# Two adj-GNN and mixture-of-experts layers on eight cores: layer 1's tokens packed into eight full blocks

## The chip, the cores and the metric

One Trainium2 chip, all 8 cores, one launch. Each core takes 8 of the 64 graphs (128 tokens of 128 features each), with no exchange between cores. The metric is the device time of the slowest core, in microseconds.

## The reference

All in float32; `ln` is a layer norm without scale. Four residual updates:

```
x += gnn0(ln(x))    # h = (1+eps)*x + adj @ x ; relu(h @ W1 + b1) @ W2 + b2      (W1 128x256)
x += moe0(ln(x))    # 8 experts, top 2 of x @ Wg + bg, unweighted: gelu(x @ W1[e] + b1[e]) @ W2[e] + b2[e]  (hidden 256)
x += gnn1(ln(x))    # touches only tokens 0 to 24 of each graph (5 overlapping node groups, normalized
                    # graph convolutions 128 -> 256 -> 128, fused with softmax(fusion_w))
x += moe1(ln(x))    # 8 experts, top 2, weighted by their softmax: gelu(x @ w1[e] + b1[e]) @ w2[e] + b2[e]  (hidden 128)
```

Tokens 25 to 127 of a graph ("rest", 103 of them) don't depend on gnn1; only the first 25 ("core") wait for it. Experts are applied to all tokens (dense) and masked by the weights.

## The kernel before

Constants (lines 13 to 57): `B = 8` graphs a core, `CORE = 25`, `REST = 103`, `PACK = 4` graphs to a pack, `PACKS = 2`. Tokens are stored turned round, rest in partitions 0 to 102 and core in 103 to 127.

**The expert loop.** `STEPS` (lines 34 to 36) is a list of 48 steps of one expert on one group of blocks: kind 0 is layer 0's experts for each of three groups of graphs, `SIZES = (2, 2, 4)` (steps 0 to 23); kind 1 is layer 1's experts on the rest tokens of a pack of 4 graphs, 4 blocks of 103 tokens each (steps 24 to 31 and 32 to 39); kind 2 is layer 1's experts on the core tokens of 4 graphs packed into one block of 100 rows, two such blocks (steps 40 to 47). So layer 1 sees ten blocks. `ROWS` (line 42) holds the rows of a block by kind.

For each step TensorE does `z_mm` (lines 735 to 752): the hidden layer, three fp32r matmuls (high and low parts of weights and tokens) over all tokens of the group as moving columns (256, 512, 412 or 200), twice in layer 0 (`HALVES`). ScalarE applies gelu (`gelu`, line 364) into a ring of 8 `hid`. `y_mm` (line 754), two steps later (`LAG = 2`), multiplies each block of `hid` as stationary operand with the second weights, 128 fp32 columns. One fp32 matmul is two MATMUL instructions in the profile. VectorE accumulates one more step later (`acc`, line 500): x2, out_r or out_c += y * weight of the expert, one SCALAR_TENSOR_TENSOR (line 515) a block. Rings: 3 `z` banks, 2 `y` banks (`y_mm` of step i waits for `acc` of step i-2).

**What runs beside the loop.** Everything else (layer norms, gnn0, routing, gnn1, splitting weights) is cut into named steps. `PE_PLACES`, `ACT_PLACES`, `DVE_PLACES` and `POOL_PLACES` (lines 68 to 120) give, for each engine, the order and the place: `("xt1", 0, 21, 1)` is step `xt1` of group 0 in loop round 21, slot 1; round -1 is ahead of the loop. `run_beside` (line 127) issues them. On TensorE slot 0 comes behind the `z` of the round's first half and ahead of its `y`, slot 1 behind that `y`, 2 and 3 likewise for the second half; on VectorE slots 0 and 1 follow the first half of the accumulate, 2 and 3 the second. Each engine runs its own list strictly in order, with semaphores between engines. The names that matter here, for layer norm k (0: gnn0, 1: moe0, 2: gnn1, 3: rest tokens for moe1, 4: core tokens for moe1): `stats{k}` (VectorE `norm_stats`, line 537, then GpSimd `rstd_pow`, line 449), `norm{k}` (`norm_apply`, line 558); for gnn0 `eye` (adj + (1+eps) I, line 566), `agg0`, `hid0`, `hid0_end`, `x1`; for an expert input `xt` (transposes on TensorE, `xt_hi` on ScalarE, `xt_lo` on VectorE), `score` (router logits; `pick` on VectorE, line 593), `rows` (weights transposed), `b2mix` and `b2add` (the experts' second bias by the weights); for gnn1 `block`, `block_scale`, `block_turn`, `block_tok`, `agg1`, `hid1`, `supp_t`, `supp`, `conv`, `fuse`, `x3c`; `split` cuts a piece of the first weights into high and low part.

`warm` (line 910) is a filler of bf16 matmuls (`WARM`, line 52: 14, 10, 4, 5, 4, 6, 6, 6 of them) on TensorE in gaps. `warm` 0 waits for nothing but a memset, `warm` 1 for the first `x_in`, `warm` 2 for the first `rstd`.

**Transfers.** SP issues all of them in one order (lines 323 to 357): group 0's `x` and `adj`, `gnn0`, group 1's, weight pieces 0, 6 and 1, group 2's, the rest of the weights and constants. Then for each group of layer 0, once its last accumulate is done, the core rows of each graph go from `x2` to their 25 rows of the packed block `x2c` (line 348). Outputs are `out_rest` (103 x 8 x 128) and `out_core` (100 x 2 x 128); the latter is the last thing stored.

Of the kernel before, what the change touches and what calls it, by code (L numbers as in the profile page):

```python
# [1038 lines left out]
```

## Time and profile before

| | |
|---|---|
| median of 3 runs | 135.81 us (135.72 to 139.01) |
| the profiled execution | 136.45 us |
| its span (slowest core, core 1) | 134.7 us |
| spans of the 8 cores | 132.7 to 134.7 us |
| busy: TensorE, VectorE, ScalarE, GpSimd | 124.0, 92.2, 52.9, 21.1 us |

All times below are from this one execution; its span runs from the first to the last instruction of a core. Times "at" are microseconds from the start of the span, on core 1 where no other is named. A row's duration of a group ("x8") runs from the first start to the last end, so the last instruction's own latency is in it.

### The profile page before, as it was taken

To read this page: it belongs to the slowest core of one execution; us is meant where nothing else is said; L and a number is where in the kernel's file an instruction comes from. 1 tells how busy PE (TensorE), PEld (TensorE's weight loads), DVE (VectorE), ACT (ScalarE), POOL (GpSimd) and SP (SyncE) were. 2 spreads that over 40 slices of the span, in tenths; PEclk is the share of its full clock that TensorE was granted. 3 is DMA by queue.
4 is the path that set the end of the run, shared out by engine and by line. 5 is a ranking of instruction groups with operands and counts; after the bars stand their busy time and mean duration, and the time that the engine had idled before them with its cause. 6 is when DMAs were issued, how large, how long until landed. Compare 5 with 4: busy or idle time off the path is not lost.

```text
span 134.7 us, 2583 instructions; the slowest of 8 cores (132.7 to 134.7 us)
## 1 busy us (share of the span) xinstructions
PE 124.0 (92%) x891; PEld 109.4 (81%) x891; DVE 92.2 (68%) x384; ACT 52.9 (39%) x106; POOL 21.1 (16%) x29
## 2 busy tenths in 40 slices
PE   6995998999999999999999999999999999988820
PEld 4673796869999998898969999698997999886810
DVE  0626589968967753766566386799998379988830
ACT  4042436563646654645425423216040433332400
POOL 2235023060300000015111030025110002220000
PEclk9999599999999999999999999999999999999996
DMA  4899999300000000000000000000000000000010
GB/s 109 172 298 297 305 353 312 110 0 0 5 0 2 8 5 0 0 6 4 5 0 0 0 0 0 7 13 0 2 0 5 0 12 26 25 5 2 22 47 24
DMA packets 4186, 7.34 MB, mean 55 GB/s; under 512 B 436, under 2 KB 2016, under 8 KB 4046
## 3 DMA queue, kind: packets, MB, share of 16 engines
q1 hardware_dynamic: 4030, 7.09, 17.4%
q10 hardware_dynamic: 144, 0.10, 0.4%
q8 instruction: 7, 0.11, 0.3%
q14 instruction: 5, 0.04, 0.1%
HBM read 6.56 MB, written 0.52 MB: 53 GB/s over the span
## 4 chain that ended last, share of the span: by engine, by line
PE 81%; DVE 6%; DMA 5%; issue 2%; ACT 1%; SPq 1%; POOL 1%; DVEq 0%
PE y L772 34%; PE z L750 8%; PE z L752 8%; PE z L751 8%; DMA x_in<-in_x 5%; PE pb L795 2%; PE y L919 2%; PE pa L844 2%; PE pc L885 2%; DVE out_c L515 1%; PE pb L802 1%; PE pb L844 1%; PE pc L802 1%; PE pc L876 1%; PE pb L876 1%
## 5 line engine op out<-in xcount | busy, mean ns | idle before, releaser
L772 PE MATMUL y<-stage,hid 128*128 128x128 f32 (+2 forms) x416 | 59.1, 277 | 0.5 <-DVE out_c L515 0.5
L772 PEld LDWEIGHTS y<-stage,hid 128*128 128x128 f32 (+2 forms) x416 | 52.6, 182 | 6.6 <-issue 4.1
L371 ACT ACTIVATE hid<-z,tiny 128x256 f32<-128x256 f32 (+3 forms) x72 | 38.3, 543 | 36.2 <-PE z L752 36.1
L515 DVE SCALAR_TENSOR_TENSOR x<-y,chosen,x 128x128 f32<-128x128 f32 x64 | 19.3, 345 | 15.4 <-PE y L772 14.8
L750 PE MATMUL z<-xt_hi,w_hi 128*128 128x256 f32 (+3 forms) x72 | 29.1, 404 | 0.0
L752 PE MATMUL z<-xt_hi,w_lo 128*128 128x256 f32 (+3 forms) x72 | 23.0, 320 | 0.0
L751 PE MATMUL z<-xt_lo,w_hi 128*128 128x256 f32 (+3 forms) x72 | 23.0, 320 | 0.0
L515 DVE SCALAR_TENSOR_TENSOR out_r<-y,share,out_r 103x128 f32<-103x128 f32 x64 | 18.0, 343 | 3.4 <-PE y L772 2.5
L453 POOL TENSOR_TENSOR rstd<-var_eps,pow_half 128x2 f32<-128x2 f32 (+4 forms) x11 | 9.0, 815 | 71.4 <-DVE var_eps L556 71.4
L752 PEld LDWEIGHTS z<-xt_hi,w_lo 128*128 128x128 f32 x72 | 13.6, 188 | 0.7
L750 PEld LDWEIGHTS z<-xt_hi,w_hi 128*128 128x128 f32 x72 | 13.8, 191 | 0.5 <-issue 0.3
L751 PEld LDWEIGHTS z<-xt_lo,w_hi 128*128 128x128 f32 x72 | 13.8, 192 | 0.1
L919 PE MATMUL y<-warm 128*128 128x256 bf16 x55 | 9.9, 346 | 1.1 <-DVE warm L720 1.1
L919 PEld LDWEIGHTS y<-warm 128*128 128x128 bf16 x55 | 6.6, 123 | 3.3 <-DVE warm L720 1.1
L515 DVE SCALAR_TENSOR_TENSOR out_c<-y,share,out_c 100x128 f32<-100x128 f32 x16 | 4.7, 345 | 1.1 <-PE y L772 0.7
L562 DVE TENSOR_SCALAR normed<-x,mean_var,rstd 128x128 f32<-128x128 f32 (+1 forms) x16 | 4.5, 340 | 0.8 <-POOL rstd L453 0.8
L551 DVE BATCH_NORM_STATS2 stats<-x_in 128x6 f32<-128x128 f32 x8 | 1.8, 282 | 4.7 <-DMA x_in<-in_x 4.7
L472 POOL TENSOR_TENSOR power<-pow_base,exponent 103x4 f32<-103x4 f32 (+1 forms) x3 | 2.7, 909 | 14.9 <-DVE exponent L612 14.9
L688 DVE TENSOR_TENSOR w_lo<-stage,w_hi 128x512 fp32r<-128x512 f32 x6 | 4.1, 686 | 0.9 <-ACT w_hi L362 0.9
L362 ACT ACTIVATE xt_hi<-pa 128x412 fp32r<-128x412 f32 (+1 forms) x3 | 1.4, 470 | 7.7 <-PE pa L815 7.7
L362 ACT ACTIVATE w_hi<-stage 128x512 fp32r<-128x512 f32 x6 | 3.7, 621 | 0.9 <-DMA stage<-in_e_w 0.9
L795 PE MATMUL pb<-agg_t,gnn 128*128 128x256 f32 (+1 forms) x8 | 3.9, 572 | 0.1
(166 smaller groups left out, 133.4 us busy)
## 6 DMA issues: line engine op xcount, KB each, us to landing
stage<-in_e_w SPq DMA_DIRECT2D x12, 256.0 KB, 9.1
late_in<-in_late SPq DMA_DIRECT2D x1, 1408.0 KB, 12.9
out_rest<-out_r SPq DMA_DIRECT2D x2, 206.0 KB
gnn<-in_gnn SPq DMA_DIRECT2D x1, 320.0 KB, 5.5
x_in<-in_x SPq DMA_DIRECT2D x2, 128.0 KB, 4.5
adj<-in_adj SPq DMA_DIRECT2D x2, 128.0 KB, 4.4
x_in<-in_x SPq DMA_DIRECT2D x1, 256.0 KB, 8.8
adj<-in_adj SPq DMA_DIRECT2D x1, 256.0 KB, 9.0
```

Source lines behind the costliest of these rows:

```text
L362: return nc.scalar.activation(dst, src, ACT.Copy)
L371: nc.scalar.activation(hid[:, q % HID_RING, 0:w], z[q % Z_RING][:, 0:w], ACT.Gelu, bias=bias)\
L453: nc.gpsimd.tensor_tensor(rstd[k][0:r, at], var_eps[k][0:r, at], pow_half[0:r, 0:at.stop - at.start], ALU.pow)\
L515: last = V.scalar_tensor_tensor(out=dst[0:r, b, :], in0=y[i % Y_RING][0:r, j * P:(j + 1) * P], scalar=weights_of[kind][0:r, b, e:e + 1], i ...
L562: last = V.tensor_scalar(normed[k][0:r, b, :], src[0:r, b, :], mean_var[k][0:r, b, 0:1], rstd[k][0:r, b:b + 1], ALU.subtract, ALU.mult)
L688: V.tensor_tensor(w_lo[:, at], stage[:, i, :], w_hi[:, at].bitcast(F32), ALU.subtract)\
L750: mm(dst, w_hi[:, cols], xt_hi[kind][:, span], start=True, stop=False)
L751: mm(dst, w_hi[:, cols], xt_lo[kind][:, span], start=False, stop=False)
L752: mm(dst, w_lo[:, cols], xt_hi[kind][:, span], start=False, stop=True).then_inc(s["z_ready"], 1)
L772: last = mm(y[i % Y_RING][0:r, j * P:(j + 1) * P], hid[:, q % HID_RING, j * r:(j + 1) * r], stage[:, piece, at:at + P], start=(c == 0), st ...
L795: mm(hid0_bank(n, c)[:, 0:g], g0_w1[:, c * P:(c + 1) * P], agg0_t[:, 0:g], start=True, stop=True)\
L919: mm(y[1][:, 0:2 * P], warm[:, 0:P], warm[:, :], start=True, stop=True)
```

## The change

- **Full blocks.** Layer 1's rest tokens of a pack of 4 graphs are 4 x 103 = 412. Graph 0 of a pack becomes the donor: its 103 rest tokens are handed out, 25 each to the 3 other graphs (the takers), which fills their 103 rest rows to 128, and the remaining 3 go to the packed core block, which has 103 rows filled then. So a pack is 3 blocks of 128 for kind 1 (`TAKERS`, `FULL`), and kind 2 works on all 128 rows of its two blocks. `ROWS` is gone; every block is 128 rows and every operation runs over 128 partitions (the 25 last rows of a packed block hold nothing that is used). An odd number of blocks is cut 1 and 2 by `part_blocks`.
- **Where the tokens come from.** New tensors `x_full` and `x_core`. In the last expert of layer 0 the accumulate of a taker is two instructions, partitions 0 to 102 into `x_full` and 96 to 127 into `x_core`. The donor's stays one, into `x2`, and SP moves its rows by 4 transfers: 3 into `x_full`, 1 into `x2c`. `stats3` waits for them and for the accumulate; for pack 0 it waits for the first half of step 15 only. `b2add0` must come before the last expert.
- **Groups** of layer 0 are 2, 4, 2 graphs in place of 2, 2, 4. Group 1's loads, in the same place of the order, are 256 KB each in place of 128 KB; group 2's are 128 KB.
- **Order.** All four lists of places are new. `warm` 1 stands behind `agg0` of group 0; `x1` of group 1 behind `xt0` of group 0; `score0` of group 0 and `warm` 6 behind the first `z` in place of ahead of it; on VectorE `stats0` of group 2 ahead of `stats1` of group 0, `norm0` and `eye` of group 2 ahead of `xt0` of group 0, and `b2add2` in round 42 in place of 46. The counts in `WARM` are the same.
- **Outputs** are 128 x 6 x 128 and 128 x 2 x 128; the host puts tokens back in their places (`tokens`).

```diff
-SIZES = (2, 2, 4)
+SIZES = (2, 4, 2)
+TAKERS = PACK - 1
+FULL = PACKS * TAKERS
+CORE_FROM = REST // 32 * 32
-BLOCKS = ([g for g in SIZES], [PACK] * PACKS, [PACKS])
-ROWS = (P, REST, PACKED)
+BLOCKS = ([g for g in SIZES], [TAKERS] * PACKS, [PACKS])
 PE_PLACES = [
-    ("warm", 0, -1, 0), ("warm", 1, -1, 0), ("agg0", 0, -1, 0), ("warm", 2, -1, 0), ("hid0", 0, -1, 0),
-    ("hid0_end", 0, -1, 0), ("warm", 3, -1, 0), ("x1", 0, -1, 0), ("agg0", 1, -1, 0), ("hid0", 1, -1, 0),
-    ("hid0_end", 1, -1, 0), ("warm", 4, -1, 0), ("x1", 1, -1, 0), ("xt0", 0, -1, 0), ("warm", 5, -1, 0),
-    ("warm", 6, -1, 0), ("score0", 0, -1, 0), ("warm", 7, 0, 2), ("rows0", 0, 1, 2), ("b2mix0", 0, 1, 3),
+    ("warm", 0, -1, 0), ("agg0", 0, -1, 0), ("warm", 1, -1, 0), ("hid0", 0, -1, 0), ("hid0_end", 0, -1, 0),
+    ("warm", 2, -1, 0), ("warm", 3, -1, 0), ("x1", 0, -1, 0), ("agg0", 1, -1, 0), ("warm", 4, -1, 0),
+    ("hid0", 1, -1, 0), ("hid0_end", 1, -1, 0), ("warm", 5, -1, 0), ("xt0", 0, -1, 0), ("x1", 1, -1, 0),
+    ("score0", 0, 0, 2), ("warm", 6, 0, 3), ("warm", 7, 1, 3), ("agg0", 2, 2, 1), ("rows0", 0, 2, 2),
...
 DVE_PLACES = [
...
+    ("stats0", 0, -1, 0), ("eye", 0, -1, 0), ("norm0", 0, -1, 0), ("stats0", 1, -1, 0), ("eye", 1, -1, 0),
+    ("gate", 0, -1, 0), ("norm0", 1, -1, 0), ("x1", 0, -1, 0), ("stats0", 2, -1, 0), ("stats1", 0, -1, 0),
+    ("norm1", 0, -1, 0), ("split", 0, -1, 0), ("norm0", 2, -1, 0), ("eye", 2, -1, 0), ("xt0", 0, -1, 0),
+    ("split", 1, -1, 0), ("x1", 1, -1, 0), ("stats1", 1, -1, 0), ("score0", 0, -1, 0), ("norm1", 1, -1, 0),
+    ("split", 2, -1, 0), ("split", 3, 1, 3), ("xt0", 1, 3, 0), ("block", 0, 4, 1), ("score0", 1, 4, 2),
...
+def taker(b):
+    return b // PACK * TAKERS + b % PACK - 1
+def part_blocks(g, part):
+    return range(part * (g // 2), g if part else g // 2)
 def width(kind, n):
-    return BLOCKS[kind][n] * ROWS[kind]
+    return BLOCKS[kind][n] * P
...
             for n in range(GROUPS):
                 sp.wait_ge(s["acc_done"], 2 * L0_END[n])
-                sp.wait_ge(ex[0]["b2_done"], n + 1)
                 for b in range(FROM[n], FROM[n] + SIZES[n]):
-                    at = b % PACK * CORE
-                    sp.dma_start(x2c[at:at + CORE, b // PACK, :], x2[REST:P, b, :]).then_inc(x2c_loaded[b // PACK], 16)
+                    h, at = b // PACK, b % PACK * CORE
+                    core = x_core[REST:P, taker(b), :] if b % PACK else x2[REST:P, b, :]
+                    sp.dma_start(x2c[at:at + CORE, h, :], core).then_inc(x2c_loaded[h], 16)
+                for b in range(FROM[n], FROM[n] + SIZES[n]):
+                    if b % PACK:
+                        continue
+                    h = b // PACK
+                    for k in range(TAKERS):
+                        sp.dma_start(x_full[REST:P, h * TAKERS + k, :], x2[k * CORE:(k + 1) * CORE, b, :])\
+                            .then_inc(x_full_loaded[h], 16)
+                    sp.dma_start(x2c[PACKED:P, h, :], x2[TAKERS * CORE:REST, b, :]).then_inc(x2c_loaded[h], 16)
...
-                for j in range(part * (g // 2), (part + 1) * (g // 2)):
+                for j in part_blocks(g, part):
                     b = groups[kind][n].start + j
...
+                    if kind == 0 and e == E - 1 and b % PACK:
+                        add(x_full[0:REST, taker(b), :], slice(0, REST))
+                        last = add(x_core[CORE_FROM:P, taker(b), :], slice(CORE_FROM, P))
+                    else:
+                        last = add(dst[:, b, :], slice(0, P))
...
                 if k == 3:
-                    dve.wait_ge(s["acc_done"], 2 * L0_END[n + 1])
-                    dve.wait_ge(ex[0]["b2_done"], n + 2)
+                    dve.wait_ge(s["acc_done"], 2 * L0_END[n + 1] if n else 2 * L0_END[1] - 1)
+                    dve.wait_ge(x_full_loaded[n], 16 * TAKERS)
```

## Rows read from the trace of the kernel before

**Rows 1.** The page, parts 1 and 4: busy time, and the chain that ended last

```profile
PE 124.0 (92%) x891; PEld 109.4 (81%) x891; DVE 92.2 (68%) x384; ACT 52.9 (39%) x106; POOL 21.1 (16%) x29
...
PE 81%; DVE 6%; DMA 5%; issue 2%; ACT 1%; SPq 1%; POOL 1%; DVEq 0%
```

**Rows 2.** The cores: span and mean granted clock

```profile
core 0: 132.7 us, clock 0.989
core 1: 134.7 us, clock 0.979
```

**Rows 3.** Windows, core 1: length, busy time of each engine, clock, DMA share, GB/s

```profile
84.95:104.02 19.07, 19.03 (x130) 15.96 (x130) 18.23 (x78) 5.38 (x11) 3.80 (x4) 1.00 0.02 5
...
117.86:129.55 11.69, 9.63 (x77) 8.37 (x76) 10.17 (x46) 3.66 (x9) 0.70 (x1) 1.00 0.04 12
18.50:53.03 34.53, 33.79 (x273) 31.38 (x273) 25.57 (x110) 19.28 (x43) 5.37 (x5) 1.00 0.18 62
```

**Rows 4.** Timeline of TensorE, core 1: start, length, line, tiles, shapes, count

```profile
1.06 5.20 PE L919 MATMUL y<-warm 128*128 128x256 bf16 x24 [1.06 <-DVE warm L720]
6.25 0.71 PE L785 MATMUL pa<-adj,normed 128*128 128x128 f32 x4
...
18.50 0.36 PE L750 MATMUL z<-xt_hi,w_hi 128*128 128x256 f32 x1
...
27.52 0.36 PE L750 MATMUL z<-xt_hi,w_hi 128*128 128x256 f32 x1
```

**Rows 5.** Timeline of TensorE, core 0: the first matmul of step 0

```profile
16.50 0.36 PE L750 MATMUL z<-xt_hi,w_hi 128*128 128x256 f32 x1
```

**Rows 6.** Windows, core 1, of the prologue (columns as in rows 3)

```profile
10.00:15.00 5.00, 3.40 (x15) 2.20 (x13) 3.44 (x12) 1.92 (x5) 1.84 (x3) 0.79 0.99 314
...
13.00:14.00 1.00, 1.00 (x4) 0.74 (x3) 0.57 (x3) 0.35 (x1) 0.39 (x1) 0.50 1.08 352
```

**Rows 7.** Timeline of VectorE, core 1: input statistics of groups 1 and 2

```profile
8.48 0.49 DVE L551 BATCH_NORM_STATS2 stats<-x_in 128x6 f32<-128x128 f32 x2 [2.28 <-DMA x_in<-in_x]
...
20.45 0.86 DVE L551 BATCH_NORM_STATS2 stats<-x_in 128x6 f32<-128x128 f32 x4
```

**Rows 8.** DMA issues on the page; the tile view of x2c (durations in ns)

```profile
x_in<-in_x SPq DMA_DIRECT2D x1, 256.0 KB, 8.8
...
L348 SPq DMA_DIRECT2D x2c<-x x8: 664/669/836, 43.2 to 88.2; - x8
```

**Rows 9.** TensorE, core 1: timeline of z at 256 and 412 columns; one piece of the chain

```profile
38.29 0.37 PE L750 MATMUL z<-xt_hi,w_hi 128*128 128x256 f32 x1
...
38.73 0.60 PE L851 MATMUL pa<-tiny,block_row 128*128 128x128 f32 x4
...
112.70 0.44 PE L750 MATMUL z<-xt_hi,w_hi 128*128 128x412 f32 x1
...
113.35 1.04 PE L772 MATMUL y<-stage,hid 128*103 128x128 f32 x8
...
113.51 0.87 PE y L772 x8
```

**Rows 10.** VectorE, core 1: timeline; and the accumulates by form

```profile
96.08 0.23 DVE L606 TENSOR_REDUCE score<-pa 103x32 f32<-103x64 f32 x1
...
99.14 0.60 DVE L515 SCALAR_TENSOR_TENSOR out_r<-y,share,out_r 103x128 f32<-103x128 f32 x2
...
121.20 2.15 DVE L515 SCALAR_TENSOR_TENSOR out_r<-y,share,out_r 103x128 f32<-103x128 f32 x8
...
L515 DVE SCALAR_TENSOR_TENSOR out_r<-y,share,out_r 103x128 f32<-103x128 f32 x64 | 18.0, 343 | 3.4 <-PE y L772 2.5 <-DVE out_r L515 0.7
```

**Rows 11.** Timelines of TensorE and SP, core 1: the last waits and the last store

```profile
121.34 0.25 PE L835 MATMUL pb<-tiny,share 100*16 100x100 f32 x1 [0.53 <-DVE share L638]
...
127.66 1.17 PE L772 MATMUL y<-stage,hid 128*100 128x128 f32 x8 [0.48 <-DVE out_c L515]
...
129.58 0.29 SPq L355 DMA_DIRECT2D out_core<-out_c  x1
```

More of the change, by code:

```diff
@@ L220, in program @@
         normed = [sb(f"normed{k}", [P, b, P]) for k, b in enumerate(blocks)]
-        ln_rows = (P, P, PACKED, REST, PACKED)
-        ln_source = (x_in, x1, x2c, x2, x3c)
+        ln_source = (x_in, x1, x2c, x_full, x3c)
         ln_groups = ([gs(n) for n in range(GROUPS)], [gs(n) for n in range(GROUPS)],
@@ L289, in program @@
         x2c_loaded = [sem(f"x2c_loaded{m}") for m in range(PACKS)]
+        x_full_loaded = [sem(f"x_full_loaded{m}") for m in range(PACKS)]
         stored = [sem(f"stored{n}") for n in range(PACKS + 1)]
@@ L394, in n_at @@
                 at = groups[k][n]
-                return slice(at.start * ROWS[k], at.stop * ROWS[k])
+                return slice(at.start * P, at.stop * P)
             def rows_copy(k, n):
@@ L632, in pick @@
                 link = chain(dve, ex[k]["soft_step"], n * 4)
-                link(V.tensor_tensor(second[k][0:r, at, :], chosen[k][0:r, at, :], wide(power[k][0:r, at], 2, E), ALU.mult),
+                link(V.tensor_tensor(second[k][:, at, :], chosen[k][:, at, :], wide(power[k][:, at], 2, E), ALU.mult),
                      wait=False)
-                link(V.tensor_scalar(total[k][0:r, at], power[k][0:r, at], 1.0, 1e-12, ALU.add, ALU.max))
-                link(V.tensor_tensor(picked[k][0:r, at, :], second[k][0:r, at, :], first[k][0:r, at, :], ALU.max), wait=False)
-                link(V.reciprocal(per_total[k][0:r, at], total[k][0:r, at]))
-                V.tensor_tensor(share[k][0:r, at, :], picked[k][0:r, at, :], wide(per_total[k][0:r, at], 2, E), ALU.mult)\
+                link(V.tensor_scalar(total[k][:, at], power[k][:, at], 1.0, 1e-12, ALU.add, ALU.max))
+                link(V.tensor_tensor(picked[k][:, at, :], second[k][:, at, :], first[k][:, at, :], ALU.max), wait=False)
+                link(V.reciprocal(per_total[k][:, at], total[k][:, at]))
+                V.tensor_tensor(share[k][:, at, :], picked[k][:, at, :], wide(per_total[k][:, at], 2, E), ALU.mult)\
                     .then_inc(ex[k]["rows"], 1)
@@ L642, in x3c_add @@
                 dve.wait_ge(s["fuse_ps"], 1)
[L643 removed]
+                V.tensor_tensor(flat(x3c[:, :, :]), pb[:, 0:PACKS * P], flat(x2c[:, :, :]), ALU.add)\
                     .then_inc(s["x3c_done"], 1)
@@ L747, in z_mm @@
                 at, cols = groups[kind][n], slice(chunk * P, (chunk + 1) * P)
-                span = slice(at.start * ROWS[kind], at.stop * ROWS[kind])
+                span = slice(at.start * P, at.stop * P)
                 dst = z[q % Z_RING][:, 0:w]
@@ L766, in y_mm @@
                         pe.wait_ge(s["acc_done"], 2 * (i - Y_RING + 1))
-                for j in range(part * (g // 2), (part + 1) * (g // 2)):
+                for j in part_blocks(g, part):
                     for c in range(halves):
@@ L1009, in layout, with tokens @@
     }
+def tokens(out_rest, out_core):
+    import numpy as np
+    found = np.zeros((B, P, P), out_rest.dtype)
+    for h in range(PACKS):
+        for k in range(PACK):
+            found[h * PACK + k, 0:CORE] = out_core[k * CORE:(k + 1) * CORE, h]
+        donor = found[h * PACK, CORE:]
+        for k in range(TAKERS):
+            found[h * PACK + 1 + k, CORE:] = out_rest[0:REST, h * TAKERS + k]
+            donor[k * CORE:(k + 1) * CORE] = out_rest[REST:, h * TAKERS + k]
+        donor[TAKERS * CORE:] = out_core[PACKED:, h]
+    return found
 def kernel(**inputs):
```

153 lines of the change are left out of this document (73 added, 80 removed), and 44 rows, old and new, of tables (ACT_PLACES, DVE_PLACES, PE_PLACES, POOL_PLACES).

## The prediction

> **What bounds the kernel now.** I read the page first: TensorE is busy 92% of the span and makes 81% of the chain that ended last, VectorE 6% [rows 1]. So the end moves when matmuls go, unless another engine stands right behind. The cores view comes second: core 1 takes 134.7 us and core 0 132.7 [rows 2]. The reader should find where the 2.0 us arise: the first matmul of the expert loop (`z` of step 0) starts at 18.50 on core 1 and at 16.50 on core 0 [rows 4, 5], and from there both need 116.2 us. The start is the only part in which the cores differ, and the slowest start sets the time.
>
> The windows come third. From 18.50 to 53.03 TensorE idles only 0.7 us, VectorE has 9 us free. From 84.95 to 104.02, layer 1's first pack, VectorE is busy 18.23 of 19.07 us [rows 3]: there both engines are full, and TensorE is held by the accumulates (two `y` banks, so the matmuls of step i wait for the accumulate of step i-2). In the last window neither is full: 9.63 and 10.17 of 11.69 us, a chain of waits.
>
> The profiled execution took 136.45 us, 1.75 more than its span; the median shown is 135.81. I work against the profiled one. 2% of this time is about what a measurement of this kernel can tell from no change.
>
> **The prologue (ahead of step 0).** Group 1 now has 4 graphs, so its `x_in` and `adj` are 256 KB each. Three things get later.
>
> First the data. Group 1's statistics began at 8.48, on landing [rows 7]. 128 KB more ahead of it at the 314 GB/s of the window 10 to 15 [rows 6] is 0.4 us: 8.9. Group 2's `x_in` (256 KB issued at about 4.5 took 8.8 us [rows 8], so it landed near 13.3) now comes near 13.7. Before, VectorE asked for it at 20.45 [rows 7]; now `stats0` of group 2 is queued ahead of `stats1` of group 0, and everything of group 0 behind it waits until 13.7.
>
> Second the fillers. `agg0` of group 0 moves ahead of the 10 matmuls of `warm` 1, which now stand between it and `hid0`. Before, 24 warm matmuls ran from 1.06 to 6.26, 0.217 us each, at half clock; the clock rose as they ended (four `agg0` matmuls in 0.71 us [rows 4]). Now 14 end at 4.1 and the engine idles till `norm0` is there at 6.25. The window 13 to 14 shows half clock (0.50) after TensorE had idled more than 1 us [rows 6]. So the rise must come later: between 6.9 (as before) and not in the prologue at all. I take about 12, from the nearest row, the 5.2 us of work that came before the rise in rows 4.
>
> Third, TensorE's work ahead of step 0 grows: group 1's `agg0` 8 matmuls, `hid0` 4 of 512 columns, `x1` 16.
>
> The schedule, from these: `agg0` 6.25 to 7.1 at half clock; 10 warm to 9.25; `hid0` to 10.95; 9 warm to 12.2; `x1` of group 0 to 13.1; `agg0` 1 to 14.0, ScalarE copy 0.6, `hid0` 1 to 16.4, relu to 17.1; `xt0` 0, then `x1` 1 to about 19.1. VectorE: `x1` add 13.6; `stats0` 2 to 14.5; `stats1` 0 to 15.3; GpSimd 0.7; `norm1` to 16.8; split, `norm0` 2, `eye` 2 to 18.4; `xt_lo` at 18.9. Both meet near 19.1; with 0.1 to 0.2 us a handoff I take 19.5, +1.0 against core 1. The bounds: 18.5 with an early rise, 21 with a rise at 15. Core 0 loses 3 us, core 1 only 1: the late landings that made core 1 the slowest are now covered, so the cores draw together.
>
> **The loop until layer 1.** The experts' matmuls of layer 0 are the same in number. What leaves the loop is the larger group's beside work: before, `agg0`, `hid0`, `x1` of 4 graphs ran inside it (0.87 + 1.74 + 1.74 us, at the 0.109 us that 8 matmuls in 0.87 show [rows 9]); now those of 2 graphs do, half of it: -2.2. `score0` 0 (4 small matmuls, 0.11 each) and one filler of 6 (0.66) come in: +1.1. Before, 18.50 to 27.52, up to `z` of step 4 [rows 4], held 1.3 us of waiting for `rows0` and `b2mix0` 0; these now come two steps later, behind the 2-step lag, and only the softer part of that wait can return. By the same sums the new order reaches this point 7.3 us after its start in place of 9.0: -1.7. From there on, `x1` (-0.87), `hid0` and the rest: -1.0, VectorE keeping ahead (5.0 us of 4-graph `x1`, statistics and scores more by step 5; a stall of 0 to 1 us, taken 0). Sum -2.7, bounds -1.1 and -3.3.
>
> **Transfers and the extra accumulates.** The donors (graphs 0 and 4) are done after groups 0 and 1, so the 8 new 12.5 KB transfers into `x_full` and `x2c` leave 2 groups or at least 10 us ahead of `stats3`. SP has nothing else then; at 0.67 us an issue [rows 8] its 8 issues after group 1 end 5.4 us later, long before group 2's. They cost nothing; without that cover the price would be their landing, some 3 us. The last expert writes takers in two pieces: 6 more accumulates of 0.26 us (8 in 2.15 us, 343 ns each on 103 partitions [rows 10]; none on 32 is in the trace, so 0.26 is the lower bound, 0.34 the upper, and I take the lower), 1.6 us of VectorE in stretches where it has room. Of it 0.5 stands in the chain of step 23; 0 to 1.2 on the path, I take 0.
>
> The back-to-back accumulates start every 0.26 us though one takes 0.34 [rows 10]: they overlap. By the Trainium skill, VectorE: DVE Perf Modes, section "Two Vector instructions with no wait between them", an instruction whose output starts in another group of 32 partitions than the last one's begins only when all earlier ones have finished. The 32-row piece and its follower would then cost about 0.09 us more each, some 1.0 us more of VectorE time, by the page's rule and the rows' two durations, which would put VectorE level with TensorE at the change of layers; no row here can show it.
>
> **Layer 1.** Steps 24 to 39 do 3 blocks in place of 4 and 384 columns in place of 412. `y` loses 2 of 8 matmuls: 0.22. `z`: its three matmuls take 0.65 us at 412 columns (112.70 to 113.35) and 0.44 at 256 (38.29 to 38.73) [rows 9], so 28 columns are 0.04. 0.26 a step, 16 steps: 4.1; with two `b2mix` of 384 columns (-0.2 each) and 4 score pairs fewer, 5.0 on TensorE.
>
> What arrives at the end differs by stage. In 84.95 to 104.02, VectorE loses 7 accumulates (1.8), a quarter of statistics, normalization, `MAX8` and the wide adds (1.2): 3.0; TensorE loses 2.5. I take 2.8. In 104.02 to 117.86 TensorE could save 1.8, but a fixed chain (convolution, relu, fusion, statistics, power, transposes, `score2`) runs there, and before too it ended in a wait of 0.53 us for `share` after a block of scores that lasts 2.6 [rows 10, 11]. It now has less cover, and y of step 38 will wait for accumulates. Bounds 0.3 and 1.8, I take 1.0. In the last stretch `b2add2` comes 4 steps earlier and the wait of 0.48 before the last 8 matmuls [rows 11] can go: -0.5 (0 to -0.5). The packed block grows from 200 to 256 columns: 8 steps of 0.04, +0.3; without rows for 128 partitions there, 0 to 0.3; I take 0.1, as the weight loads hide part. The last store grows from 100 to 128 rows of a transfer that took 4 to 5 us after 129.58 [rows 11]: +0.1.
>
> **Is there room at the change of layers?** Steps 16 to 23 now take 1.6 us each in place of 3.2, while `stats3`, `norm3`, `xt1` and `score1` of pack 0 (about 5.3 us) sit beside them. Adding VectorE from step 18 to the last `b2add1` gives 31.8 us, TensorE with its waits about 31.0 to `supp_t`. Equal, so no stall in my sum, but none of it is spare.
>
> **Sum.** 134.7 + 1.0 - 2.7 - 2.8 - 1.0 - 0.5 + 0.1 + 0.1 = 128.9 us of span, with 1.75 around it 130.6 us. As the median lay 0.6 below the profiled run because core 1's late start isn't in every run, and that difference shrinks now, I give 130.5.
>
> **Rivals.**
> 1. VectorE takes over. It is within 1 us of TensorE from step 18 to 34; with 0.1 us more a handoff over some 16 steps, the block of 2.8 us for `score1` between two accumulates (96.08 to 99.14 before [rows 10]) in 2-graph steps, and the pieces of the last expert, it adds 1.5 to 2.5: 132.5. For: the 18.23 of 19.07. Against: it loses more work there than TensorE.
> 2. The prologue costs nothing, the clock rising early: z at 18.5 or before, 129.3.
> 3. Slower: TensorE stays at half clock through the prologue and into the loop. Then `x1` of group 0 ends near 14.9, `hid0` 1 near 20.6, `x1` 1 near 25.3, where step 0 begins; +5.8 on the forecast is 136.3, level with before. From a first `z` at 25.5 on it decides; half clock over the first two steps adds 2: 138.5. For: the idle time from 4.1 to 6.25 and the 0.50 of rows 6. Against: warm matmuls still fill most gaps. A rise at 15 to 18 gives 132.5 to 134.
> 4. The chain around the fusion doesn't shorten and the loop's waits return: -3.5 in all, 133.0.
>
> **Chances.** Forecast (129 to 131.8) 0.60; rival 1 0.15; rival 2 0.10; rival 4 0.06; of rival 3 the late rise 0.06, the slower end 0.03. The range 128.3 to 133.4 leaves out the far side of rivals 3 and 4. Faster by over 2% means below 133.1: 0.88; within 0.09; slower 0.03.
>
> **What would show it.** First `z` of step 0 near 19.5 on all cores and spans within 1 us of each other; half clock shown near 10; from that `z` to the end 109.5 us in place of 116.2; layer 1's `y` groups of 6 matmuls with starts 1.18 us a step; VectorE above 90% from step 18 on; `stats3` never waiting for `x_full`. It is wrong if `z` starts after 21, if TensorE idles over 1 us between steps 16 and 34, or if layer 1 alone saves under 3 us.

## The result, and the profile after

The median went from 135.78 us (135.72 to 139.01) to 132.1 us (131.84 to 132.64, 4 runs): ratio 0.9736, 95% interval 0.9691 to 0.978. The forecast was 130.5, with 128.3 to 133.4 as its range. Some executions of each kernel fall into a slower state of the chip: the medians here count them, the ratios don't. The profiled execution took 132.35 us, with a span of 130.0 on core 7, the slowest. So 2.35 us lie around the span, 0.6 more than before.

The page (busy time; the chain that ended last):

```profile
PE 119.5 (92%) x853; PEld 105.5 (81%) x853; DVE 89.4 (69%) x364; ACT 53.2 (41%) x106; POOL 19.8 (15%) x29
...
PE 77%; DVE 10%; issue 6%; DMA 2%; POOL 2%; ACT 1%; DVEq 0%; POOLq 0%
```

The cores (span, granted clock):

```profile
core 0: 128.5 us, clock 1.000
...
core 7: 130.0 us, clock 0.987
```

Against [rows 1], TensorE has lost 4.5 us and still makes most of the chain, but VectorE's share of it has grown from 6 to 10%. The windows of core 1 between the same matmuls as in [rows 3]; the stretch after the first one comes second (length, busy time of each engine, clock, DMA share, GB/s):

```profile
84.48:101.64 17.16, 16.77 (x112) 14.45 (x111) 15.34 (x65) 5.13 (x11) 3.26 (x4) 1.00 0.01 3
101.64:115.07 13.43, 12.90 (x103) 12.33 (x101) 9.30 (x33) 5.15 (x10) 1.43 (x2) 1.00 0.04 16
115.07:126.67 11.60, 9.84 (x73) 8.50 (x72) 9.33 (x41) 3.95 (x9) 0.70 (x1) 1.00 0.05 18
```

The first is 1.9 us shorter than in [rows 3], not 2.8. VectorE lost 2.9 us of work there, close to the 3.0 worked out, but it is no longer what fills the stretch: 15.34 of 17.16. TensorE, which was busy for 19.03 of the 19.07 us before, now has small waits, 0.33 us here and 0.28 and 0.59 us further on, each for an accumulate. The longest (core 1):

```profile
118.84 0.46 PE L797 MATMUL y<-stage,hid 128*128 128x128 f32 x2 [0.59 <-DVE out_r L534]
```

A finding makes all comparisons below sharp: from the first `z` on, all eight cores of an execution run through the same stretches within some 0.05 us of each other, but for single disturbed stretches, mostly half-clock episodes. So I cut each profile at five marks on TensorE and SP. In this table, read from the timelines, each number is the median of the eight cores; b_groups and the others are the experiments below.

| kernel | first z (slowest) | to z of step 26 | to `supp_t` | to z of step 40 | to last store's issue | to the end |
|---|---|---|---|---|---|---|
| before | 16.8 (18.50) | 66.22 | 18.64 | 14.53 | 11.72 | 5.06 |
| after | 20.0 (21.25) | 64.13 | 16.70 | 14.12 | 11.60 | 2.18 |
| b_groups | 19.8 (20.51) | 64.36 | 18.72 | 15.05 | 12.23 | 4.52 |
| a_sizes224 | 16.7 (19.24) | 66.00 | 20.21 | 13.92 | 11.31 | 2.18 |
| a_no_pieces | 20.0 (20.98) | 63.98 | 16.19 | 14.12 | 11.60 | 2.22 |
| a_piece_order | 19.6 (19.85) | 63.98 | 16.46 | 14.12 | 11.60 | 2.18 |
| b_both128 | 16.6 (16.97) | 66.21 | 18.63 | 14.53 | 11.69 | 2.17 |

Two things stand out in the first two lines. The start is later than forecast. And 2.9 us went where I had put +0.1: between the last store's issue and the end. The first leads to the experiments on the prologue, the second to those on the stores, and the stretches between them to the ones that take the change apart.

### The profile page after: what moved, and what is told of

Same layout as the page of the kernel before. It is cut to its first block, busy times and chain, and to the rows that moved or that the text cites. A ratio compares the mean times of both kernels' runs of the same rounds, so it can differ in the third digit from the quotient of the medians.

```text
span 130.0 us, 2492 instructions; the slowest of 8 cores (128.2 to 130.0 us)
## 1 busy us (share of the span) xinstructions
PE 119.5 (92%) x853; PEld 105.5 (81%) x853; DVE 89.4 (69%) x364; ACT 53.2 (41%) x106; POOL 19.8 (15%) x29
## 4 chain that ended last, share of the span: by engine, by line
PE 77%; DVE 10%; issue 6%; DMA 2%; POOL 2%; ACT 1%; DVEq 0%; POOLq 0%
PE y L797 31%; PE z L775 8%; PE z L777 8%; PE z L776 8%; DVE out_r L534 3%; PE pc L909 2%; DMA x_in<-in_x 2%; POOL rstd L470 2%; PE pb L820 2%; PE pc L820 2%; PE pc L827 2%; PE y L943 2%; DVE stats L576 1%; PE pa L868 1%; DVE normed L587 1%
## 5 line engine op out<-in xcount | busy, mean ns | idle before, releaser
L797 PE MATMUL y<-stage,hid 128*128 128x128 f32 x384 | 56.0, 277 | 1.4 <-DVE out_r L534 1.2
L389 ACT ACTIVATE hid<-z,tiny 128x256 f32<-128x256 f32 (+2 forms) x72 | 38.6, 544 | 40.3 <-PE z L777 40.3
L797 PEld LDWEIGHTS y<-stage,hid 128*128 128x128 f32 x384 | 50.6, 191 | 5.2 <-issue 3.6
L775 PE MATMUL z<-xt_hi,w_hi 128*128 128x256 f32 (+2 forms) x72 | 28.9, 402 | 0.0
L777 PE MATMUL z<-xt_hi,w_lo 128*128 128x256 f32 (+2 forms) x72 | 23.0, 320 | 0.0
L776 PE MATMUL z<-xt_lo,w_hi 128*128 128x256 f32 (+2 forms) x72 | 22.9, 318 | 0.0
L470 POOL TENSOR_TENSOR rstd<-var_eps,pow_half 128x2 f32<-128x2 f32 (+3 forms) x11 | 9.1, 824 | 57.1 <-DVE var_eps L581 57.0
L534 DVE SCALAR_TENSOR_TENSOR out_r<-y,share,out_r 128x128 f32<-128x128 f32 x48 | 13.6, 343 | 3.8 <-PE y L797 3.3
L534 DVE SCALAR_TENSOR_TENSOR out_c<-y,share,out_c 128x128 f32<-128x128 f32 x16 | 4.9, 346 | 1.3 <-PE y L797 1.0
L587 DVE TENSOR_SCALAR normed<-x_in,mean_var,rstd 128x128 f32<-128x128 f32 x8 | 2.7, 390 | 1.4 <-POOL rstd L470 1.4
```

The lines of the kernel that those rows point to most:

```text
L389: nc.scalar.activation(hid[:, q % HID_RING, 0:w], z[q % Z_RING][:, 0:w], ACT.Gelu, bias=bias)\
L470: nc.gpsimd.tensor_tensor(rstd[k][:, at], var_eps[k][:, at], pow_half[:, 0:at.stop - at.start], ALU.pow)\
L534: return V.scalar_tensor_tensor(out=to, in0=y[i % Y_RING][rows, j * P:(j + 1) * P], scalar=weights_of[kind][rows, b, e:e + 1], in1=src[row ...
L587: last = V.tensor_scalar(normed[k][:, b, :], src[:, b, :], mean_var[k][:, b, 0:1], rstd[k][:, b:b + 1], ALU.subtract, ALU.mult)
L775: mm(dst, w_hi[:, cols], xt_hi[kind][:, span], start=True, stop=False)
L776: mm(dst, w_hi[:, cols], xt_lo[kind][:, span], start=False, stop=False)
```

## Experiments: the stores

On the last stretch of before, SP waits 4.3 us for the last store to land; after, 1.4 us (core 1 of each, before first; the numbers are us in total, times, longest us):

```profile
SPq L357 <- DMA out_core<-out_c: 4.3, 1, 4.3
...
SPq L375 <- DMA out_core<-out_c: 1.4, 1, 1.4
```

The last store has 100 rows before and 128 after. Two stores of `out_r` stand ahead of it, of 103 rows before and 128 after. Four kernels tell these apart.

**a_store100**

```diff
-sp.dma_start(outs[1], out_c[:, :, :])
+sp.dma_start(outs[1][0:PACKED, :, :], out_c[0:PACKED, :, :])
```

> The changed kernel, its last store cut to rows 0 to 99 of out_c (rows 100 to 127 are left unstored). Theory (row count): before, the last store of 100 rows took 4.3 us of waiting after its issue, at 20 to 87 GB/s; of 128 rows it took 1.4 us, at 250 GB/s; the row count alone does it. Then the time from the last issue to the end of the span goes from 2.2 us back to 4.5 to 5.1 us and the time from 132.1 to about 134.9. Rival (queue): the last store of before stood behind the 103-row store of out_r issued 6.2 us earlier, which was still moving; here that one has 128 rows, so the tail stays 2.2 to 2.5 us and the time 132.1 to 132.4.

This kernel leaves rows 100 to 127 of the packed output unwritten, three of which hold results.

Measured: ratio to before 0.9748 (0.9702 to 0.9794), end 2.37 us after the issue. The 100 rows are innocent. SP's wait, core 1:

```profile
SPq L375 <- DMA out_core<-out_c: 1.6, 1, 1.6
```

**b_last128** (before; VectorE fills the unused partitions of `out_c` first)

```diff
-sp.dma_start(outs[1], out_c[0:PACKED, :, :])
+sp.dma_start(outs[1], out_c[:, :, :])
```

> The kernel before, with only the last store of 128 rows; those of out_r stay at 103. Theory (own row count): tail about 2.3 us, 133.0. Rival (held by the 103-row store still moving ahead of it): the tail stays over 4 us, 135 to 135.8. Half and half would be seen as a tail of 3 to 4 us.

Measured: 1.003 (0.9994 to 1.0066), end 5.01 us after the issue. So my row-count theory, as I had put it, fell twice: it is not the last store. Windows of this run, core 1 (columns as above), and its wait:

```profile
111.00:113.00 2.00, 2.00 (x17) 1.98 (x16) 1.93 (x10) 0.60 (x1) 0.70 (x1) 1.00 0.07 26
...
129.00:131.00 2.00, 0.00 (x0) 0.00 (x0) 0.00 (x0) 0.00 (x0) 0.00 (x0) 1.00 0.21 73
```

```profile
SPq L357 <- DMA out_core<-out_c: 4.2, 1, 4.2
```

The first window shows the first store of `out_r`, issued at 106: a DMA share of 0.07 and 26 GB/s. 0.07 of sixteen DMA engines is about one engine. The trace's DMA records show the store whole: 103 packets of 2 KB, one behind the other, 9.2 us from the first to the last. The second such store is issued some 6 us before the last one and is still moving when the loop ends. The profile of before shows it too, ahead of the last issue (core 1):

```profile
125.00:129.50 4.50, 3.35 (x28) 2.91 (x27) 3.85 (x13) 1.28 (x3) 0.00 (x0) 1.00 0.07 25
```

There the second store is issued at 123.38 and its last packet is over at 133.44, 1.2 us before the end of the span; the last store was issued at 129.58. The changed kernel stores 192 KB in 128 rows; windows of after, core 1, the second store of `out_r` and the last store:

```profile
120.00:121.00 1.00, 1.00 (x10) 1.00 (x11) 0.89 (x3) 0.26 (x1) 0.00 (x0) 1.00 0.54 197
...
127.50:128.00 0.50, 0.00 (x0) 0.00 (x0) 0.00 (x0) 0.00 (x0) 0.00 (x0) 1.00 0.73 250
```

**b_both128** (all stores of before with 128 rows; the last one as in b_last128)

```diff
-sp.dma_start(outs[0][:, ms(m), :], out_r[0:REST, ms(m), :])
+sp.dma_start(outs[0][:, ms(m), :], out_r[:, ms(m), :])
```

> The kernel before, with all three stores of 128 rows (the 25 and 28 rows more are not used; two early VectorE memsets fill them). Theory (row count): the tail from the last issue shrinks from 5.1 to about 2.3 us, time 135.8 - 2.8 = 133.0. Rival (the tail is short for another reason, such as fewer bytes of layer 1 in flight): 135.8 or slightly more, as it stores more bytes.

Measured: 133.4 against 135.34 us, ratio 0.9853 (0.9799 to 0.9907), the end 2.17 us after the issue and everything else as before (table). This edit alone brings 1.5% where the whole change brings 2.6. The time fell by 1.9 and not by 2.9 us. In the profiled execution cores 1 and 4 have a half-clock episode in the last stretch, which is 1.6 us longer on them; core 1:

```profile
122.00:124.00 2.00, 2.00 (x12) 2.00 (x11) 0.61 (x2) 0.49 (x2) 0.00 (x0) 0.50 0.34 131
```

Behind a store of 103 rows such an episode costs nothing, as core 4 of b_groups (below) shows: its last store is issued 1.5 us later in the stretch than on the other cores (13.76 in place of 12.23), and the end comes 1.6 us sooner after it (2.95 in place of 4.52). The end was set by the store ahead, and the faster store uncovers the episodes.

**b_store104** (before, the last store left at 100 rows)

```diff
-sp.dma_start(outs[0][:, ms(m), :], out_r[0:REST, ms(m), :])
+sp.dma_start(outs[0][:, ms(m), :], out_r[0:104, ms(m), :])
```

> The kernel before, with its two stores of out_r of 104 rows in place of 103 (row 103 is not used; one early VectorE memset fills it); the last store stays at 100 rows. Theory (103 rows are moved by one DMA engine alone, as the share of 0.07 in the windows shows, since 103 can't be divided among them; 104 = 8 x 13 can): the stores of out_r are over in 2 to 3 us, the wait at the end is 1.4 to 1.8 us in place of 4.3, time 135.2 - 2.5 = 132.7. Rival (a whole multiple of 16 rows, or all 128, is needed): the wait stays over 3.5 us, time 135.

Measured: 0.9879 (0.9847 to 0.9912), end 2.33 us after the issue. One row more, and the packets of the `out_r` store take 1.2 to 1.4 us in place of 9.2 (0.8 with 128 rows). Window of the first such store, core 1:

```profile
109.00:111.00 2.00, 2.00 (x19) 1.97 (x18) 1.40 (x5) 1.04 (x2) 0.00 (x0) 1.00 0.36 107
```

The Trainium skill, DMA: Bandwidth & Descriptors, section "Why a DMA increments its semaphore by 16 and not by 1", states the rule: a copy is split over the largest number of engines up to 16 that divides its outer dimension, 100 partitions over 10. By it 103 rows, a prime number, go to 1 engine, 104 to 13, 128 to 16. The runs agree: share 0.07 at 103 rows, and SP's last wait 1.5 to 1.7 us with 100 and with 104. They don't prove it alone: the three quick counts are all multiples of 4, and no odd number with divisors, such as 105, was tried.

## Experiments: the parts of the change

**b_groups** (before, with the new groups and all four new lists of places, blocks of 103 as before)

```diff
-SIZES = (2, 2, 4)
+SIZES = (2, 4, 2)
```

> The kernel before with groups of 2, 4, 2 and the new order of the steps beside the loop, without full blocks. From the two traces by stage: first z 18.5 to 21.2 on the slowest core (+2.75), layer 0 -1.4, layer 1 and the stores as before (0): about +1.3, 137.1. Rival 1 (the new order carries part of layer 1's 3.3 us): 135 or below. Rival 2 (late statistics: graphs 4 to 7 done later, layer 1 waits): 138 or more.

Measured: 137.76 us, 1.019 (1.0131 to 1.0249). Alone, groups and order make the kernel slower, by somewhat more than expected. By stretch: first `z` +3.0, loop to step 26 -1.9, layer 1 until the last store +1.1, end -0.5. What full blocks add on top of it, the difference between b_groups and after: -0.2 in the loop, -3.6 in layer 1, -2.3 at the end. The +1.1 was not in my sum: with these lists, made for 3 blocks, TensorE waits 2.4 us in layer 1 of 4 blocks, against 1.3 before. How much of it remains with 3 blocks can't be read from this run.

**a_sizes224**: is the new grouping needed, then? The changed kernel with `SIZES = (2, 2, 4)`, SP's transfers into `x_full` ahead of those into `x2c`, and the old lists with these places moved (TensorE above, VectorE below; ScalarE's `xt1` of pack 1 a round later too):

```diff
-("xt1", 1, 29, 0)
+("xt1", 1, 30, 0)
...
-("stats3", 1, 26, 2), ("norm3", 1, 28, 0), ("stats2", 1, 28, 2), ("xt1", 1, 29, 2)
+("stats3", 1, 28, 1), ("norm3", 1, 29, 1), ("xt1", 1, 30, 1), ("stats2", 1, 30, 2)
```

> The changed kernel (full blocks, stores of 128 rows) with the old groups 2, 2, 4 and the old order of the steps; the transfers into x_full are issued ahead of those into x2c, and statistics, normalization and transposes of pack 1 in layer 1 stand 1 to 2 steps later. Theory (the groups of 2, 4, 2 cost 2.4 us and only serve to have graph 4 done early): time before 135.3, minus 2.9 for the stores, minus 3.3 for layer 1, plus 0 to 1 for the later donor: 129 to 130.3, 2 us under the changed kernel. Rival (the donor's chain: 3 of 8 issues of 0.67 us and the landing after the last accumulate of layer 0 reach past step 30 and stop VectorE and with it the accumulates): 133 to 134, first z still at 16.5 to 18.5, waits of 3 us or more on x_full in steps 26 to 32.

Measured: 134.26 us, 0.9932 (0.9907 to 0.9957). My theory fell and the rival holds, though the wait on `x_full` is 1.7 us and not 3. The start is as early as before, and with the loop 1.9 us longer this kernel is still 1.5 us ahead of the changed one at step 26. It loses that in the stretch to `supp_t`, which takes 20.0 us on the undisturbed cores, 3.3 more than in the changed kernel and more even than with 4 blocks. The waits, core 1, 80 us on:

```profile
DVE stats L576 <- DMA x_full<-x: 1.7, 1, 1.7
```

```profile
PE y L797 <- DVE out_r L534: 2.5, 2, 2.2
```

VectorE asks for the donor's tokens too early, even in round 28, and TensorE waits 2.2 us for the accumulate queued behind. On four cores (2, 3, 5 and 6) half clock follows this wait and costs another 0.4 to 1.4 us. With graph 4 in group 1 the last transfer into `x_full` is issued 10 us ahead of `stats3`, which doesn't wait for it: the late start is the price of that. Later places for `stats3` weren't tried.

**a_no_pieces**

This kernel leaves the last expert of layer 0 out of the core rows of the takers.

```diff
-core = x_core[REST:P, taker(b), :] if b % PACK else x2[REST:P, b, :]
+core = x2[REST:P, b, :]
...
-                        last = add(x_core[CORE_FROM:P, taker(b), :], slice(CORE_FROM, P))
```

> The changed kernel without the six 32-row accumulates of the last expert of layer 0: the core rows of graphs 1 to 3 and 5 to 7 lack that expert's part. Theory (VectorE has room there; TensorE is 100% busy from step 4 to 26): 0 to -0.2 us. Rival (VectorE takes over at the change of layers, each piece and its follower held up by 0.36 to 0.39 us): -0.7 to -1.5 us.

Measured: 0.9673 (0.9632 to 0.9714). The stretches say -0.15 and -0.51, 0.66 us in all: just under the lower end of the rival. The pieces in the changed kernel, VectorE's timeline of core 1 at the end of group 1 (step 15's accumulates):

```profile
69.09 0.35 DVE L534 SCALAR_TENSOR_TENSOR x_full<-y,chosen,x 103x128 f32<-103x128 f32 x1 [1.04 <-PE y L797]
69.45 0.36 DVE L534 SCALAR_TENSOR_TENSOR x_core<-y,chosen,x 32x128 f32<-32x128 f32 x1
69.83 0.35 DVE L534 SCALAR_TENSOR_TENSOR x_full<-y,chosen,x 103x128 f32<-103x128 f32 x1
...
70.59 0.35 DVE L534 SCALAR_TENSOR_TENSOR x<-y,chosen,x 128x128 f32<-128x128 f32 x1
70.86 0.34 DVE L534 SCALAR_TENSOR_TENSOR x_full<-y,chosen,x 103x128 f32<-103x128 f32 x1
```

Read the starts: 0.35 to 0.40 us apart wherever the first partition changes, 0.27 where it doesn't (70.59 to 70.86). That is the rule that the prediction had quoted from the Trainium skill, VectorE: DVE Perf Modes, section "Two Vector instructions with no wait between them", and left out of its sum; the trace agrees with it.

**a_piece_order** keeps the pieces and only sorts them within a half step:

```diff
-                        add(x_full[0:REST, taker(b), :], slice(0, REST))
-                        last = add(x_core[CORE_FROM:P, taker(b), :], slice(CORE_FROM, P))
+                        low.append((j, x_full[0:REST, taker(b), :], slice(0, REST)))
+                        high.append((j, x_core[CORE_FROM:P, taker(b), :], slice(CORE_FROM, P)))
...
+                for one in (high + low if part else low + high):
+                    last = add(*one)
```

> The changed kernel; in the last expert's steps of layer 0 the accumulates of one half step are sorted by first partition (first half: 103 or 128 rows, then the 32-row pieces; second half the other way round), same instructions. Theory (an accumulate that starts in other partitions than the one ahead begins 0.36 to 0.39 us after it in place of 0.26): 4 of 10 changes of partitions go in groups 1 and 2, VectorE is done 0.2 us earlier at the end of layer 0, and as TensorE waits on it there, the stretches from z of step 4 to z of step 40 shorten by 0.1 to 0.3 us. Rival (the piece's own time counts, not its place): no change over 0.03 us in any stretch.

Measured: 0.9704 (0.9682 to 0.9726); -0.15 and -0.24 us in the two stretches, 0.39, a little over the theory's 0.1 to 0.3. More than half of what the pieces cost was their order. It does the whole work; no stretch from the first `z` on is longer than the changed kernel's, and two are shorter. The intervals of the two ratios overlap, so the stretches carry this, not the medians.

## Experiments: the start

Medians first: the first `z` is 3.2 us later. Part of it is in front of the chain: statistics of group 1 (on landing of its `x_in`, now 256 KB) start at 8.79 in place of 8.08, medians of the cores. The rest is the chain itself. From that start to the first `z`, core 1 of b_both128, whose clock never falls, needs 16.57 - 7.83 = 8.74 us, and its other seven cores the same within 0.01; after, core 1 needs 20.11 - 8.99 = 11.12. So 0.7 and 2.4. 1.7 of the 2.4 lie ahead of the group's first matmul, in the normalization and `eye` of 4 graphs: it starts 4.6 us after the statistics in a_fill (below; 13.75 - 9.13), 2.9 in before. Core 7, the slowest (timeline of TensorE, then windows):

```profile
1.06 3.17 PE L943 MATMUL y<-warm 128*128 128x256 bf16 x14 [1.06 <-DVE warm L745]
...
9.73 1.06 PE L827 MATMUL pa<-gnn,hid_t 128*128 128x128 f32 x8
13.38 1.16 PE L810 MATMUL pc<-adj,normed 128*128 128x128 f32 x8 [2.59 <-DVE normed L587]
...
21.25 0.36 PE L775 MATMUL z<-xt_hi,w_hi 128*128 128x256 f32 x1
```

```profile
15.00:16.00 1.00, 0.94 (x2) 0.50 (x2) 0.50 (x4) 0.17 (x1) 0.83 (x2) 0.50 1.00 296
```

At half clock `hid0` and what follows cost core 7 another 1.4 us (12.49 in place of 11.1). Core 1 of before had such an episode too [rows 6]: its 18.50 - 8.48 are 10.02 us, 1.28 over 8.74. Four kernels change the order around this chain.

**a_warm_first**

```diff
-("warm", 0, -1, 0), ("agg0", 0, -1, 0), ("warm", 1, -1, 0), ("hid0", 0, -1, 0),
+("warm", 0, -1, 0), ("warm", 1, -1, 0), ("agg0", 0, -1, 0), ("hid0", 0, -1, 0),
```

> The changed kernel with the 10 matmuls of warm 1 back ahead of agg0 0. Theory (the start hangs on normalization of group 1: VectorE 8.8 to 13.3, then agg0, ScalarE, hid0, x1 of 4 graphs): x1 of group 0 comes 1 us earlier, the first z 0 to 0.4 us earlier; time -0.4 to 0 against the changed kernel (ratio to before 0.971 to 0.975). Rival (my prediction: the fillers behind agg0 0 delay the clock's rise and with it the chain by about 1 us): first z near 18.8, time -1, ratio 0.967.

Measured: 133.41 us, 0.985 (0.9802 to 0.9898; two executions carry this ratio), first `z` 20.3 in the median, 21.85 on the slowest core. Neither expectation: the old place is no better, and by these two executions 1% worse. Core 1, TensorE's timeline and a window:

```profile
9.47 1.06 PE L827 MATMUL pa<-gnn,hid_t 128*128 128x128 f32 x8
12.50 1.53 PE L810 MATMUL pc<-adj,normed 128*128 128x128 f32 x8 [1.97 <-DVE normed L587]
```

```profile
14.00:15.00 1.00, 1.00 (x6) 0.59 (x4) 0.62 (x5) 0.60 (x1) 0.83 (x2) 0.50 1.00 311
```

TensorE gets to full speed early, is done with group 0 early, idles 1.97 us for the normalization of group 1, and is at half clock when the long `hid0` comes. So it went on four of the eight cores. On the other four the chain from the statistics to the first `z` took 10.7 to 11.2 us, against 11.1: the early full speed shortens it by nothing or little. In the changed kernel, TensorE is on six cores at half speed in front and busy with fillers for longer. The filler's new place doesn't cost a microsecond, as I had it; that it helps by keeping the engine busy into group 1 is how I read these traces, and not shown apart.

**a_fill** keeps `warm` 1 in front, as in a_warm_first, and puts 14 fillers into that gap:

```diff
-("x1", 0, -1, 0), ("agg0", 1, -1, 0), ("warm", 4, -1, 0),
+("x1", 0, -1, 0), ("warm", 8, -1, 0), ("agg0", 1, -1, 0), ("warm", 4, -1, 0),
-WARM = (14, 10, 4, 5, 4, 6, 6, 6)
+WARM = (14, 10, 4, 5, 4, 6, 6, 6, 14)
```

> The changed kernel with the 10 matmuls of warm 1 back ahead of agg0 0 (as in the run before) and 14 more fillers between x1 of group 0 and agg0 of group 1. Theory (TensorE must not idle in front of agg0 of group 1; where it idled 2 us there, a half-clock stretch of 3.4 us followed on some cores, and elsewhere half-speed fillers took up the time): agg0 of group 1 at 12.5 to 13.4, hid0 and x1 at full speed, first z at 18.8 to 19.6 on all cores (20.1 in the mean, 21.25 at most, in the changed kernel): ratio to before 0.962 to 0.967. Rival (the start hangs on normalization of group 1 and what follows, whatever the fillers do; half-clock stretches fall at random): first z 19.5 to 21.5, ratio 0.973 to 0.985.

Measured: 132.52 us, 0.9799 (0.9777 to 0.9821); first `z` 19.7 in the median, 20.5 at most. After the first fillers no half clock is left in the prologue of any core, though TensorE still idles up to 1.7 us ahead of `agg0` of group 1, and the start moves by a mere 0.3. Core 1 (VectorE, then TensorE):

```profile
9.13 0.87 DVE L576 BATCH_NORM_STATS2 stats<-x_in 128x6 f32<-128x128 f32 x4 [3.43 <-DMA x_in<-in_x]
```

```profile
13.75 1.16 PE L810 MATMUL pc<-adj,normed 128*128 128x128 f32 x8 [1.72 <-DVE normed L587]
...
20.22 0.37 PE L775 MATMUL z<-xt_hi,w_hi 128*128 128x256 f32 x1
```

20.22 - 9.13 = 11.09 again. The fillers aren't on the path; the rival, normalization of group 1 and what hangs on it, holds. Where the time of the median went (it is not below the changed kernel's) stays open: the ends of three cores took 0.7 us longer after the last store's issue.

**a_x1_late** (on VectorE `xt0` of group 0 and `split` 1 also move ahead of `norm0` and `eye` of group 2)

```diff
-("xt0", 0, -1, 0), ("x1", 1, -1, 0), ("score0", 0, 0, 2), ("warm", 6, 0, 3),
+("xt0", 0, -1, 0), ("warm", 6, -1, 0), ("score0", 0, 0, 2), ("x1", 1, 0, 3),
```

> The changed kernel with x1 of group 1 (16 matmuls, 1.8 us) behind the first z, in place of 6 fillers, which fill the wait for xt_lo instead; VectorE does xt_lo ahead of norm0 2 and eye 2. Theory (z of step 0 stands in TensorE's queue behind x1 of group 1): first z at 18.7 in place of 20.1 (core 1), but 1.8 us of x1 then lie in the loop and only the 1.3 us in which z started earlier come back: time -0.5 to 0. Rival (z is held by xt_lo, VectorE): first z 19.8 or later, time 0 to +1.

Measured: 134.02 us, 0.9893 (0.9832 to 0.9954). The first `z` comes 1.2 us earlier, as expected, but the stretch to `z` of step 4 is 9.81 us in place of 7.54. 1.1 of these 2.3 us are `x1` in the place of 6 fillers; the rest is a wait that I hadn't seen, as group 1's second normalization is late too:

```profile
27.32 0.66 PE L840 MATMUL pc<-tiny,normed 128*128 128x128 f32 x4 [1.06 <-DVE normed L587]
```

**a_gnn_later** (the changed kernel with the sorted pieces of a_piece_order, and a_fill's order with 4 fillers in place of 14)

```diff
             load_group(0)
+            load_group(1, edges=False)
             sp.dma_start(gnn0[:, :], a["gnn0"]).then_inc(s["gnn0_loaded"], 16)
-            load_group(1)
+            load_group(1, x=False)
```

> The changed kernel with the sorted 32-row pieces and the fillers of the two runs before (4 in place of 14 behind x1 of group 0), and in SP's queue x_in of group 1 (256 KB) ahead of the weights gnn0 (320 KB), adj of group 1 behind them. Theory (on undisturbed cores the first z comes 11.1 us after the statistics of group 1 begin, and these begin when x_in has landed): the statistics begin up to 1.07 us earlier (320 KB at 300 GB/s), 7.6 in place of 8.6 in the mean; adj of group 1 still lands near 9.5 and gives back up to 0.4; first z at 18.7 to 19.2 in the mean in place of 19.7, and 0.4 us from the sorted pieces: ratio to before 0.961 to 0.968. Rival (the weights come too late: hid0 of group 0 begins near 9 and x1 of group 0, ahead of agg0 of group 1 in TensorE's queue, takes over the start): first z 19.7 or later, ratio 0.970 to 0.980.

Measured: 131.71 us, 0.9705 (0.964 to 0.9771). The two halves of the expectation both came, on different cores. The statistics begin at 7.3 in the mean, earlier even than expected. On core 0 the first `z` follows at 17.78, the earliest of any run with the new groups. On core 2 the weights are late, the clock is low, and `x1` of group 0 pushes group 1 back (TensorE):

```profile
9.30 1.19 PE L826 MATMUL pa<-agg_t,gnn 128*128 128x256 f32 x2 [2.30 <-DMA gnn<-in_gnn]
...
20.30 0.36 PE L781 MATMUL z<-xt_hi,w_hi 128*128 128x256 f32 x1
```

With five cores at 19.7 to 20.3 the slowest is no earlier than in a_piece_order, and neither is the time.

## Why the prediction was near, and where it was wrong

The time came out 1.6 us over the forecast, inside the range, and the direction was right. But that small distance is luck: it is a sum of larger errors of both signs. Without the 2.9 us that came from the stores, for which I had +0.1, the time would have been 135.0 (132.1 + 2.9, an estimate), outside the range and less than 1% under before. Slowest core of before against slowest core of after, in us:

| step of the sum | forecast | measured |
|---|---|---|
| first `z` | +1.0 | +2.75 |
| loop until layer 1 | -2.7 | -2.1 |
| window 84.95 to 104.02 | -2.8 | -1.9 |
| window 104.02 to 117.86 | -1.0 | -0.4 |
| last stretch with the packed block | -0.4 | -0.1 |
| last store | +0.1 | -2.9 |
| around the span | 0 | +0.6 |
| sum | -5.8 | -4.1 |

**The last store** is the step that failed outright. I read "a transfer that took 4 to 5 us after 129.58" [rows 11] as the price of the last store, and priced its growth. The four kernels on the stores show that the 4.3 us belong for the most part (2.9 us) to the 103-row store of `out_r` ahead of it, which the full blocks turn into one of 128 rows. I had looked at what is issued last, not at what is still moving.

**The start** was outside the step's own bounds by the slowest core (+2.75 against 0 to +2.5): its `z` starts at 21.25, and "after 21" was one of my signs of being wrong. The median core has 20.0, where 19.5 was forecast. The schedule of TensorE and VectorE had the right order of size, but I started from core 1 as it was and took its lateness for late landings. Of its 2.0 us over core 0, 0.7 was landing [rows 7], 1.3 its half-clock episode. I expected such things to be covered; the longer chain of 4 graphs covers nothing, as it is itself the path (11.1 against 8.7 us from the statistics), and core 7 had its episode again. "Spans within 1 us of each other" was missed: 128.2 to 130.0, though closer than before. Rise of the clock: the 24 fillers of before and the 14 of the changed kernel run at half speed as expected; `agg0` and 10 fillers behind it too on six cores, and on cores 6 and 7 `agg0` was already at full speed. But this step of my argument didn't matter, as a_fill shows.

**The loop until layer 1.** Up to `z` of step 4, 7.5 us were measured where 7.3 was worked out, -1.5 against -1.7. The 1.3 us of waiting for `rows0` and `b2mix0` that I counted there before are 0.6 by the trace (core 1 of before):

```profile
21.54 0.69 PE L844 MATMUL pa<-b_diag,rows_t 16*128 16x256 f32 x2 [0.60 <-ACT rows_t L362]
```

From there on -0.6 against -1.0: `b2mix0` 0, 0.6 us that stood in the first stretch before, is done in the second, and TensorE is busy there all the time but 0.1 us before and all the time after. VectorE kept ahead through this stretch, and SP's transfers cost nothing: `stats3` never waits for `x_full`. a_sizes224 shows what they cost without their cover, 1.7 us of VectorE's and 2.2 of TensorE's waiting.

**Layer 1.** The direct costs held: groups of 6 matmuls and starts 1.2 us apart, and b_groups against after gives 3.6 us for full blocks in layer 1, where I had 4.2. The rest of the difference lies in two places. The pieces of the last expert, for which I wrote "0 to 1.2 on the path, I take 0", cost 0.66 (a_no_pieces), 0.39 of it by the held starts (a_piece_order): the term was mis-sized, and the Trainium skill's rule, quoted above, named the reason. And the stretch around the fusion gave 0.4 of 1.0, within its bounds; TensorE waits 0.28 us for an accumulate in it and 0.59 us for one behind it. Rival 1, VectorE taking over, is therefore partly true: it holds TensorE up by 1.2 us in all, 0.4 of it between steps 16 and 34, not by 1.5 to 2.5, and it is above 90% from step 18 to 24 only (11.34 of 12.45 us, 91%), 76% in the two steps behind and 89% in the window above (15.34 of 17.16). Nor was TensorE held by the accumulates there before, as I had it: it was busy for 19.03 of 19.07 us. Rival 2 fell, rival 3 too: half clock cost 1.4 us on the slowest core, not the whole prologue. Rival 4 fell in its mechanism: the stretch around the fusion did get shorter, and no wait is left in the loop up to step 26. Layer 1 alone saved 2.4 us by the two profiles, under the 3 us that I had named as a sign against me; the 3 are only reached when b_groups is the baseline.

**Around the span** 0.6 us more. It comes with the change: the medians over executions are 1.8 us for before, b_both128, b_last128 and b_store104, 2.3 for b_groups and 2.1 to 2.4 for all kernels with full blocks. So it isn't the rows of the stores; what it is stays open.

## What to carry to other kernels

When a kernel's end is a transfer, look in the windows for what still moves before the last issue, and at the share of the DMA engines: 0.07 during a store of 206 KB was one engine of sixteen at work, and the row count, 103, was the cause. 103 rows to 104 took 2.7 us off the end and 1.2% off the time.

Where a larger group moves into the prologue, look at the chain from its load through normalization to its last matmul: here it set the start, however the fillers stood. A wait in the middle of it can bring half clock on top, as on four cores of a_warm_first. And a term priced from the slowest core must first be cleared of what made that core slow.
